# One core, a Mamba block with a mixture of experts: sums of h1's two normalizations from accumulating additions, squares on ScalarE

## The chip, the cores and the metric

One core of a Trainium2 chip runs the whole program. The metric is the device time in microseconds. The program was run three times; its median is what the change is measured against.

## What is computed

The input x is 8 x 1024 tokens of 256 channels. It is normalized (xn, eps 1e-5). Two branches work on xn and their results are added to x. All is fp32.

```python
x = L0_attn_x
xn = _layernorm(x, axis=-1)
x = x + _L0_attn_ref(xn, ...) + _L0_ffn_ref(xn, ...)

# _L0_attn_ref
h = _mamba(x, in_proj_w, conv_w, conv_b, x_proj_w, dt_proj_w, dt_proj_b, A_log, D, out_proj_w)
h = _ln(h + x, ln1_w, ln1_b)
f = jnp.einsum('bld,ed->ble', h, ffn_w1) + ffn_b1
f = jnp.where(f >= 0, f, SLOPE * f)
f = jnp.einsum('ble,de->bld', f, ffn_w2) + ffn_b2
return _ln(f + h, ln2_w, ln2_b)
```

`_mamba` is a selective scan over time with 512 inner channels and 16 states: h = exp(dt A) h + dt B x, y = sum over states of C h. `_ln` takes mean and variance over the 256 channels of a token, with eps 1e-12. `_L0_ffn_ref` routes each token to 2 of 8 experts of width 128 with GELU. The change concerns the two `_ln` of the first branch: the tile they work on is `h1` (in the profile: hres).

## The kernel before, in words

**Blocks and slots.** The tokens are cut into 16 blocks of 512 (two to a sequence). A block's scan has 16 states x 4 groups of 128 channels = 64 steps, and each step is a slot. Every engine has its own program, in which `weave` walks over the slots: at a slot it first issues `main(slot)`, then whatever the side streams (`pre`, `attn`, `moe`, `gates`, `experts`, ...) have due there. A stream says when with `yield at + n`: the work behind it is issued at slot n or, where n is smaller than the stream's last one, at once. Order in an engine is thus written by hand; between engines it is semaphores. While block c is scanned, `pre(c + 1)` prepares the next block, `moe(c)` runs the experts, and `attn(c - 1)` finishes the block before (its `at` is `STEPS * (c + 1)`). So the last block's attn work has no scan beside it: it is the tail.

**Main work of a slot s.** ScalarE makes the decay `dA` of step s + 3 (LA, L793) with Exp into one of three PSUM banks (NDA), so it waits until the scan that last used the bank is done; steps 29 and 30 (S_OWN) have tiles of their own in SBUF and are made at slot 25. GpSimd makes the products `bu` (L987), two steps at a time and two pairs ahead (LU), in three buffers. VectorE runs the scan (L613), `hrows`, with the state carried over in odd blocks. TensorE turns the result of step s - 4 (`turn`, L374), four transposes into one of two banks `hT`. VectorE adds C times it to y (`add_up`, L625) at slot s - 5; one state of 16 goes over ScalarE and GpSimd (`term`, L802, L1003).

**The post work on h1, `attn(c)`.** GpSimd multiplies y by SiLU(z); TensorE transposes and projects into `side_ps` (in the tail into other free banks, too). VectorE adds xn (L732) at slots 14 and 24, each time two of four 256-wide rows of tokens (512 columns), and signals `s_hres`. `stats` (L716, L722) issues four BN_STATS at slots 25 and 26 and four BN_AGGR at 27. GpSimd's `rsqrt` (L1089 to L1094) at slot 26 makes the scale and shift with four small instructions. ScalarE's `normalize` (L910) applies them at slots 28 and 29. TensorE transposes h1 (L533, slots 31 and 33), ScalarE moves it to `h1T` (hresT, L936), then come F1 (L541), the leaky ReLU into `fT` (L942), and F2 with the residual (L550, L553). VectorE adds fb2 (L741) at slots 47 and 52, statistics follow at 52, 52, 54, rsqrt at 55, normalize at 56 and 57. GpSimd multiplies by ln2 and adds the rest (L1108, L1114); SyncE stores the block.

**Beside it.** `pre` (for blocks from 2 on) takes its own sum and squares on ScalarE (L824, L831), each an ACTIVATE with a second row ACTIVATION_READ_ACCUMULATOR. At slot 25 ScalarE runs GELU (L973) and SiLU of xs (L869), each with a table load, at slot -1 SiLU of z (L923), at 44 Softplus (L887).

## Time and profile before

| | |
|---|---|
| time, median of 3 runs | 2204.45 us (2200.06 to 2204.61) |
| profiled execution | 2203.69 us, span 2201.9 us |
| granted TensorE clock | 0.949 |
| instructions | 29349 |
| GpSimd waiting for the aggregations (L1089 <- L722) | 52.0 us, 17 times, 27.5 the longest |
| TensorE waiting for a y update (L374 <- L625) | 142.1 us, 121 times |

The span runs from the first to the last instruction of the profiled execution; its own time lies 1.8 us above it. Busy shares are of the span. A wait names what came last. In a timeline a row has a start, a duration and, where there is one, the idle time before it with its releaser; equal neighbours are merged (x4).

### The profile page before, as it was taken

The page shows a single profiled execution, that of the slowest core. Times are in us where ns is not written, and L with a number is a line of the kernel's source. Part 1 is how long each engine was busy: PE and PEld are TensorE (multiplying, and loading weights), DVE is VectorE, ACT ScalarE, POOL GpSimd, SP SyncE. Part 2 cuts the span into 40 slices and gives each one's busy share as a digit, 9 for nine tenths or more (in the row PEclk, how much of TensorE's full clock was granted, in tenths as well). Part 3 has the DMA queues.
Part 4 walks back from the last instruction along what each step waited for, and adds up shares of the span by engine and source line. Part 5 has one row for each costly group of instructions (what it writes and reads, how often), then busy time and mean ns, then how long its engine had stood idle before and what let it go on. Part 6 is the DMA issues. An engine that isn't in the chain of part 4 may idle for free.

```text
span 2201.9 us, 29349 instructions
## 1 busy us (share of the span) xinstructions
PE 1915.9 (87%) x9526; PEld 1336.4 (61%) x9526; DVE 2094.1 (95%) x2701; ACT 1557.9 (71%) x2407; POOL 1850.6 (84%) x1510
## 2 busy tenths in 40 slices
PE   7779798998989899897988979899897989989795
PEld 5346475765648566574765648566574756647564
DVE  4899999999999999999999999999999999999991
ACT  5666777768677776867778677776867767686641
POOL 4687898978989798997989889898898979898871
PEclk8899999999999999999999999999999999999898
DMA  4211212222122222212222222222212122221210
GB/s 155 61 60 44 86 52 62 72 68 87 55 76 64 67 73 65 90 53 66 64 69 82 61 75 70 60 71 69 84 56 71 58 77 73 63 82 51 74 45 10
DMA packets 103896, 149.86 MB, mean 68 GB/s; under 512 B 10936, under 2 KB 53568, under 8 KB 103616
## 3 DMA queue, kind: packets, MB, share of 16 engines
q1 hardware_dynamic: 103744, 147.99, 22.0%
q8 instruction: 76, 1.25, 0.2%
q14 instruction: 76, 0.62, 0.1%
HBM read 138.78 MB, written 9.18 MB: 67 GB/s over the span
## 4 chain that ended last, share of the span: by engine, by line
DVE 40%; PE 26%; issue 15%; POOL 12%; ACT 6%; DVEq 0%; DMA 0%; POOLq 0%; SPq 0%; ACTq 0%
DVE hrows L613 22%; DVE y L625 12%; POOL bu L987 8%; PE hT L374 5%; PE moe_ps L589 4%; PE side_ps L541 3%; PE side_ps L550 3%; DVE pre_ps L689 3%; PE side_ps L486 3%; PE pre_ps L460 2%; ACT dA_ps L793 1%; POOL hid L1154 1%; PE pre_ps L445 1%; PE pre_ps L437 1%; POOL xs L1082 1%
## 5 line engine op out<-in xcount | busy, mean ns | idle before, releaser
L987 POOL TENSOR_TENSOR bu<-xs,bbc 128x1024 f32<-128x1024 f32 x512 | 1222.9, 2394 | 137.1 <-DVE hrows L613 125.5
L793 ACT ACTIVATE dA_ps<-dt,alog_s 128x512 f32<-128x512 f32 x992 | 677.3, 688 | 474.2 <-DVE hrows L613 468.8
L374 PEld LDWEIGHTS hT<-ident,hrows 128*128 128x128 f32 x4096 | 496.7, 146 | 417.5 <-DVE y L625 157.9
L374 PE MATMUL hT<-ident,hrows 128*128 128x128 f32 x4096 | 619.0, 284 | 144.1 <-DVE y L625 142.1
L625 DVE SCALAR_TENSOR_TENSOR y<-hT,cT,y 128x512 f32<-128x512 f32 x960 | 699.0, 728 | 32.4 <-PE hT L374 30.0
L613 DVE TENSOR_TENSOR_SCAN hrows<-dA_ps,carry,bu 128x512 f32<-128x512 f32 x496 | 629.1, 1272 | 0.0
L613 DVE TENSOR_TENSOR_SCAN hrows<-dA_ps,bu 128x512 f32<-128x512 f32 x496 | 598.7, 1212 | 3.9 <-ACT dA_ps L793 3.4
L568 PE MATMUL moe_ps<-xnT,m1w 128*128 128x512 f32 x512 | 247.1, 605 | 30.0 <-ACT hid L959 30.0
L589 PE MATMUL moe_ps<-m2w,hid 128*128 128x256 f32 x1024 | 239.4, 379 | 0.0
L589 PEld LDWEIGHTS moe_ps<-m2w,hid 128*128 128x128 f32 x1024 | 190.8, 190 | 23.9
L1154 POOL TENSOR_TENSOR hid<-hid,grow 128x512 f32<-128x512 f32 x128 | 169.8, 1332 | 1.0 <-DMA grow<-g_rows 1.0
L568 PEld LDWEIGHTS moe_ps<-xnT,m1w 128*128 128x128 f32 x512 | 87.9, 192 | 100.4 <-issue 62.3
L541 PE MATMUL side_ps<-hresT,f_s 128*128 128x512 f32 x244 | 120.5, 617 | 17.4 <-ACT yT L942 15.6
L486 PE MATMUL side_ps<-win_s,xnT 128*128 128x512 f32 x256 | 120.8, 594 | 0.0
L426 PE MATMUL pre_ps<-xnT,win_s 128*128 128x512 f32 x244 | 117.6, 605 | 1.5 <-DVE xs L689 0.8
L550 PE MATMUL side_ps<-f_s,yT 128*128 128x256 f32 x496 | 117.6, 380 | 0.8 <-ACT yT L942 0.8
L1003 POOL TENSOR_TENSOR y<-y,term 128x512 f32<-128x512 f32 x64 | 80.7, 1272 | 41.2 <-ACT term L802 41.2
L505 PE MATMUL side_ps<-wout_s,yT 128*128 128x256 f32 x496 | 114.8, 379 | 0.7 <-ACT yT L928 0.7
L959 ACT ACTIVATE hid<-moe_ps,mb_s 128x512 f32<-128x512 f32 x128 | 87.1, 680 | 39.9 <-PE moe_ps L568 38.2
L505 PEld LDWEIGHTS side_ps<-wout_s,yT 128*128 128x128 f32 x496 | 90.6, 190 | 11.3 <-ACT yT L928 0.9
L550 PEld LDWEIGHTS side_ps<-f_s,yT 128*128 128x128 f32 x496 | 89.4, 190 | 11.5 <-ACT yT L942 1.8
L689 DVE SCALAR_TENSOR_TENSOR pre_ps<-xpad,wconv_s,pre_ps 128x512 f32<-128x512 f32 x122 | 90.9, 745 | 1.6 <-ACT pre_ps L855 1.6
(192 smaller groups left out, 2436.6 us busy)
## 6 DMA issues: line engine op xcount, KB each, us to landing
bbc<-b_rows SPq DMA_DIRECT2D x256, 256.0 KB, 3.3
grow<-g_rows SPq DMA_DIRECT2D x128, 256.0 KB, 3.4
m1w<-in_m SPq DMA_DIRECT2D x128, 128.0 KB, 2.0
xn<-in_x SPq DMA_DIRECT2D x16, 512.0 KB, 5.0
xres<-in_x SPq DMA_DIRECT2D x16, 512.0 KB, 5.0
out_y<-hres SPq DMA_DIRECT2D x15, 512.0 KB, 3.2
win_s<-in_win SPq DMA_DIRECT2D x1, 1024.0 KB
f_s<-in_f SPq DMA_DIRECT2D x2, 512.0 KB, 5.3
```

The lines of the kernel that those rows point to most:

```text
L374: t = pe.transpose(hT[i % NHT][:, g * P:(g + 1) * P], hrows[:, (q * G + g) % NH, j * P:(j + 1) * P], ident[:, :])
L486: t = pe.matmul(side_ps[:, :], xnT[c % 2][:, k, j * P:(j + 1) * P], win_s[:, k, DI:2 * DI], start=(k == 0), stop=(k == K - 1))
L505: t = pe.matmul(post_bank(c, 2 * r)[:, j % 2 * DM:(j % 2 + 1) * DM], yT[:, g, j * P:(j + 1) * P], wout_s[:, g, :], start=(g == 0), stop=(g ...
L541: t = pe.matmul(post_bank(c, m)[:, :], f1_s[:, k, m * P:(m + 1) * P], h1T[:, k, :], start=(k == 0), stop=(k == K - 1))
L550: t = pe.matmul(post_bank(c, j - j % 2)[:, j % 2 * DM:(j % 2 + 1) * DM], fT[:, m, j * P:(j + 1) * P], f2_s[:, m, :], start=(m == 0), stop= ...
L568: t = pe.matmul(moe_ps[:, :], m1w[i % NM1][:, k, :], xnT[c % 2][:, k, :], start=(k == 0), stop=(k == K - 1))
L589: t = pe.matmul(bank, hid[:, ex, j * P:(j + 1) * P], m2w[ex][:, :], start=False, stop=(ex == E - 1))
L613: dve.tensor_tensor_scan(hrows[:, s % NH, :], dA_tile(s), bu[s // 2 % NBU][:, s % 2, :], 0.0 if first else carry[:, n, g:g + 1], ALU.mult, ...
L625: dve.scalar_tensor_tensor(out=y[c % 2][:, j, :], in0=hT[i % NHT][:, :], scalar=cT[c % 2][:, j, n:n + 1], in1=y[c % 2][:, j, :], op0=ALU.m ...
L793: act.activation(dA_tile(s), dt[c % 2][:, g, :], ACT.Exp, scale=nega[:, g, n:n + 1]).then_inc(s_dA, 1)
L987: pool.tensor_tensor(bu[i % NBU][:, :, :], xs[c % 2][:, 2 * half:2 * half + 2, :], bbc[q % NBB][:, :].unsqueeze(1).to_broadcast([P, 2, T]) ...
L1154: pool.tensor_tensor(hid[:, ex, :], hid[:, ex, :], grow[i % 2][:, :], ALU.mult).then_inc(s_mg, 1)
```

## The change

`stats` goes. VectorE's four 512-wide additions of a block become eight 256-wide `scalar_tensor_tensor` instructions, which add and also give the sum over the 256 channels (`accum_out`) into `post_sum`. GpSimd makes minus the mean from it (`s_nm`). ScalarE takes the squares of h1 minus the mean with their sums (`s_sq`), four instructions, into `h1T` as a place for the unused output. GpSimd's `rsqrt` then needs three instructions more (variance plus eps, power, shift). Slots on all engines are set anew: the addition goes from 14, 24 to 13, 26 and from 47, 52 to 47, 53; -mean stands at 28 and 55, the squares at 29 and 55, rsqrt at 30 and 57, normalize at 32, 33 and 58, 59, TensorE's transposes of h1 at 33 and 35. The tiles post_st and post_mv and the semaphore s_postst are replaced by post_sum, post_nm, post_sq, s_nm and s_sq. The rest of the diff are slots.

```diff
@@ -186,11 +186,11 @@
-        S_INP, S_DT, S_SOFT, S_SKIP = (5, 9, 16, 23), (35, 38, 39, 41), 44, (43, 46, 48, 50)
-        S_GT, S_GELU = (23, 25), 25
+        S_INP, S_DT, S_SOFT, S_SKIP = (5, 9, 16, 23), (34, 36, 37, 41), 44, (43, 46, 48, 50)
+        S_GT, S_GELU = (19, 25), 25
         S_OWN = tuple(S_GELU + LA + 1 + i for i in range(2))
-        S_YT, S_OUT, S_F1, S_F2 = (6, 7, 15, 17), (11, 9, 20, 22), (36, 37, 40, 42), (44, 46, 48, 51)
-        S_M1, S_GATE, S_M2 = (5, 7, 10, 12, 13, 15, 17, 18), (27, 31, 32, 37, 37, 40, 46, 51), (53, 52, 56, 58, 61, 63, 65, 66)
+        S_YT, S_OUT, S_F1, S_F2 = (6, 7, 15, 17), (11, 9, 20, 22), (37, 39, 41, 43), (45, 46, 48, 51)
+        S_M1, S_GATE, S_M2 = (6, 8, 10, 12, 13, 15, 17, 18), (27, 33, 28, 36, 37, 45, 46, 51), (53, 52, 55, 57, 61, 63, 65, 66)
         assert S_M1[-1] < S_GT[0] < S_GT[1] <= S_GELU
@@ -324,13 +324,13 @@
-                yield STEPS * (c - 1) + 33
+                yield STEPS * (c - 1) + 34
                 w.wait_ge(s_brows, c + 1)
-                yield STEPS * (c + 1) + 66
+                yield STEPS * (c + 1) + 69
                 w.wait_ge(s_resid, 2 * c + 2)
@@ -432,7 +432,7 @@
-                        yield at + 29 + g
+                        yield at + 30 + g
                     w.wait_ge(s_xs, xs_done(c, g))
@@ -460,7 +460,7 @@
-                yield at + 51
+                yield at + 52
                 w.wait_ge(s_yin, J * (c + 1))
@@ -478,7 +478,7 @@
-                    yield at - 11 + 2 * j
+                    yield at - 10 + 2 * j
                     w.wait_ge(s_yin, J)
@@ -524,7 +524,7 @@
-                    yield at + 31 + 2 * k
+                    yield at + 33 + 2 * k
                     w.wait_ge(s_hn, 2 * c + 1)
@@ -650,7 +650,7 @@
-                    yield at - 8 - early(c)
+                    yield at - 10 - early(c)
                     w.wait_ge(s_x[b], 16)
@@ -706,41 +706,31 @@
                     yield 5
                     logits()
 
-            def stats(n, slots):
-
-                for r in range(2):
-                    yield slots[r]
-                    w.wait_ge(s_hres, 2 * n + r + 1)
-                    w.wait_ge(s_postst, 2 * n)
-                    for j in (2 * r, 2 * r + 1):
-                        t = dve.bn_stats(post_st[:, j, :], h1[:, j, :])
-                t.then_inc(s_postst, 1)
-                yield slots[2]
-                w.wait_ge(s_postst, 2 * n + 1)
-                w.wait_ge(s_postrs, 4 * n)
-                for j in range(J):
-                    t = dve.bn_aggr(post_mv[:, j, :], post_st[:, j, :])
-                t.then_inc(s_postst, 1)
-
             def attn(c):
                 b, at = c % 3, STEPS * (c + 1)
                 for r in range(2):
-                    yield at + (14, 24)[r]
+                    yield at + (13, 26)[r]
                     w.wait_ge(s_omm, 2 * c + r + 1)
                     w.wait_ge(s_out, 16 * c)
                     w.wait_ge(s_xn, c + 1)
-                    dve.tensor_tensor(h1[:, 2 * r:2 * r + 2, :], post_bank(c, 2 * r)[:, :].rearrange("p (j d) -> p j d", j=2),
-                                      xn[b][:, 2 * r:2 * r + 2, :], ALU.add).then_inc(s_hres, 1)
-                yield from stats(2 * c, (at + 25, at + 26, at + 27))
+                    w.wait_ge(s_nm, 2 * c)
+                    for j in (2 * r, 2 * r + 1):
+                        t = dve.scalar_tensor_tensor(
+                            out=h1[:, j, :], in0=post_bank(c, 2 * r)[:, j % 2 * DM:(j % 2 + 1) * DM], scalar=1.0, in1=xn[b][:, j, :],
+                            op0=ALU.mult, op1=ALU.add, accum_out=post_sum[:, j:j + 1])
+                    t.then_inc(s_hres, 1)
                 for r in range(2):
-                    yield at + (47, 52)[r]
+                    yield at + (47, 53)[r]
                     w.wait_ge(s_f2mm, 2 * c + r + 1)
                     w.wait_ge(s_h1tr, K * (c + 1))
                     w.wait_ge(s_hn, 2 * c + 1)
                     w.wait_ge(s_wrest, N_WREST)
-                    dve.tensor_tensor(h1[:, 2 * r:2 * r + 2, :], post_bank(c, 2 * r)[:, :].rearrange("p (j d) -> p j d", j=2),
-                                      fb2_s[:, :].unsqueeze(1).to_broadcast([P, 2, DM]), ALU.add).then_inc(s_hres, 1)
-                yield from stats(2 * c + 1, (at + 52, at + 52, at + 54))
+                    w.wait_ge(s_nm, 2 * c + 1)
+                    for j in (2 * r, 2 * r + 1):
+                        t = dve.scalar_tensor_tensor(
+                            out=h1[:, j, :], in0=post_bank(c, 2 * r)[:, j % 2 * DM:(j % 2 + 1) * DM], scalar=1.0, in1=fb2_s[:, :],
+                            op0=ALU.mult, op1=ALU.add, accum_out=post_sum[:, j:j + 1])
+                    t.then_inc(s_hres, 1)
 
             def finish():
 
@@ -765,7 +755,7 @@
-                yield at + 10
+                yield at + 15
                 w.wait_ge(s_gem, c + 1)
@@ -817,13 +807,13 @@
-                    yield at - 16
+                    yield at - 17
                     w.wait_ge(s_x[b], 16 * (c // 3 + 1))
-                    yield at - 12
+                    yield at - 11
                     w.wait_ge(s_presum, c - 1)
@@ -832,14 +822,14 @@
-                    yield at - 4 + r - early(c)
+                    yield at - 3 + r - early(c)
                     w.wait_ge(s_prers, 6 * c + 4)
-                    yield at + 2 * k
+                    yield at + 1 * k
                     w.wait_ge(s_tr, K * c + k + 1)
@@ -903,9 +893,17 @@
 
             def normalize(n, at):
 
+                yield at - 3
+                w.wait_ge(s_nm, n + 1)
+                w.wait_ge(s_sq, n)
+                w.wait_ge(s_f2mm, 2 * ((n + 1) // 2))
+                for j in range(J):
+                    t = act.activation(h1T[:, j // 2, j % 2 * DM:(j % 2 + 1) * DM], h1[:, j, :], ACT.Square,
+                                       bias=post_nm[:, j:j + 1], accum_out=post_sq[:, j:j + 1])
+                t.then_inc(s_sq, 1)
                 for r in range(2):
                     yield at + r
-                    w.wait_ge(s_postrs, 4 * (n + 1))
+                    w.wait_ge(s_postrs, 3 * (n + 1))
                     for j in (2 * r, 2 * r + 1):
                         t = act.activation(h1[:, j, :], h1[:, j, :], ACT.Identity,
                                            bias=post_mr[:, j:j + 1], scale=post_rs[:, j:j + 1])
@@ -927,10 +925,11 @@
-                yield from normalize(2 * c, at + 28)
+                yield from normalize(2 * c, at + 32)
                 for k in range(K):
-                    yield at + 33 + 2 * k
+                    yield at + 34 + 2 * k
                     w.wait_ge(s_h1tr, K * c + k + 1)
+                    w.wait_ge(s_sq, 2 * c + 1)
                     w.wait_ge(s_f2mm, 2 * c)
@@ -941,11 +940,11 @@
-                yield from normalize(2 * c + 1, at + 56)
+                yield from normalize(2 * c + 1, at + 58)
 
-                yield at + 8
+                yield at + 7
                 w.wait_ge(s_gd, c + 1)
@@ -1033,11 +1032,11 @@
-                    yield at - 15
+                    yield at - 16
                     w.wait_ge(s_presum, c - 1)
-                yield at - 5 - early(c)
+                yield at - 8 - early(c)
                 w.wait_ge(s_xn, c)
@@ -1063,7 +1062,7 @@
-                yield at - 11
+                yield at - 12
                 w.wait_ge(s_conv, (DC - 1) * G * c)
@@ -1083,25 +1082,30 @@
 
             def rsqrt(n, at):
 
+                yield at - 2
+                w.wait_ge(s_hres, 2 * (n + 1))
+                w.wait_ge(s_postrs, 3 * n)
+                pool.tensor_scalar(post_nm[:, :], post_sum[:, :], -1.0 / DM, 1.0, ALU.mult, ALU.mult).then_inc(s_nm, 1)
                 yield at
-                w.wait_ge(s_postst, 2 * (n + 1))
+                w.wait_ge(s_sq, n + 1)
                 w.wait_ge(s_hn, n)
-                pool.tensor_scalar(post_ve[:, :], post_mv[:, :, 1], 1e-12, 1.0, ALU.add, ALU.mult).then_inc(s_postrs, 1)
-                w.wait_ge(s_postrs, 4 * n + 1)
-                pool.tensor_scalar(post_mr[:, :], post_mv[:, :, 0], -1.0, 1.0, ALU.mult, ALU.mult).then_inc(s_postrs, 1)
+                pool.tensor_scalar(post_ve[:, :], post_sq[:, :], 1.0 / DM, 1e-12, ALU.mult, ALU.add).then_inc(s_postrs, 1)
+                w.wait_ge(s_postrs, 3 * n + 1)
+                w.wait_ge(s_ms, N_MS)
                 pool.tensor_tensor(post_rs[:, :], post_ve[:, :], mhalf[:, :], ALU.pow).then_inc(s_postrs, 1)
-                w.wait_ge(s_postrs, 4 * n + 3)
-                pool.tensor_tensor(post_mr[:, :], post_mr[:, :], post_rs[:, :], ALU.mult).then_inc(s_postrs, 1)
+                w.wait_ge(s_postrs, 3 * n + 2)
+                w.wait_ge(s_nm, n + 1)
+                pool.tensor_tensor(post_mr[:, :], post_nm[:, :], post_rs[:, :], ALU.mult).then_inc(s_postrs, 1)
 
             def attn(c):
                 p, at = c % 2, STEPS * (c + 1)
-                for j, z_at in enumerate((4, 3, 8, 8)):
+                for j, z_at in enumerate((4, 5, 9, 10)):
                     yield at + z_at
                     w.wait_ge(s_szm, c + 1)
                     wait_added(w, J * DS * (c + 1) - J + j)
                     pool.tensor_tensor(y[p][:, j, :], y[p][:, j, :], gz[:, j, :], ALU.mult).then_inc(s_yz, 1)
-                yield from rsqrt(2 * c, at + 26)
-                yield from rsqrt(2 * c + 1, at + 55)
+                yield from rsqrt(2 * c, at + 30)
+                yield from rsqrt(2 * c + 1, at + 57)
                 for r in range(1 if c == NC - 1 else 0, 2):
                     yield at + 63 + r
                     w.wait_ge(s_hn, 2 * c + 2)
@@ -1116,13 +1120,13 @@
-                yield at - 6
+                yield at - 3
                 w.wait_ge(s_prers, 6 * (c + 1))
-                yield at + 4
+                yield at + 2
                 w.wait_ge(s_ginv, 2 * (c + 1))
@@ -1131,16 +1135,16 @@
-                yield at + 5
+                yield at + 4
                 w.wait_ge(s_gtop, c + 1)
-                yield at + 7
+                yield at + 5
                 w.wait_ge(s_gex, c + 1)
-                yield at + 16
+                yield at + 19
                 w.wait_ge(s_gsum, 2 * (c + 1))
```

## Rows read from the trace of the kernel before

**Rows 1.** The page, part 1: busy time, share of the span, instructions of each engine.

```profile
PE 1915.9 (87%) x9526; PEld 1336.4 (61%) x9526; DVE 2094.1 (95%) x2701; ACT 1557.9 (71%) x2407; POOL 1850.6 (84%) x1510
```

**Rows 2.** Windows: stretch, its length, busy us and instructions per engine, clock, DMA.

```profile
600.00:1600.00 1000.00, 889.33 (x4479) 619.62 (x4479) 987.49 (x1265) 745.40 (x1156) 877.08 (x709) 0.96 0.23 70
```

**Rows 3.** Waits of VectorE, whole run: us in total, times, longest.

```profile
DVE y L625 <- PE hT L374: 30.0, 68, 2.5
...
DVE hrows L613 <- ACT dA_ps L793: 3.4, 4, 1.4
```

**Rows 4.** Waits for VectorE's scans, whole run.

```profile
ACT dA_ps L793 <- DVE hrows L613: 468.8, 491, 6.4
...
POOL bu L987 <- DVE hrows L613: 125.5, 82, 4.5
```

**Rows 5.** Timeline of VectorE, second h1 statistics: start, us, line, tiles.

```profile
1075.97 0.68 DVE L741 TENSOR_TENSOR hres<-side_ps,fb_s 128x512 f32<-128x512 f32 x1
1076.57 1.40 DVE L716 BATCH_NORM_STATS2 post_st<-hres 128x6 f32<-128x256 f32 x4
1077.88 0.21 DVE L703 COPY cT<-pre_ps 128x64 f32<-128x64 f32 x1
```

**Rows 6.** The same timeline, around the first aggregations.

```profile
1028.02 0.37 DVE L722 BATCH_NORM_AGGREGATE post_mv<-post_st 128x2 f32<-128x6 f32 x4
1028.31 1.25 DVE L613 TENSOR_TENSOR_SCAN hrows<-dA_ps,carry,bu 128x512 f32<-128x512 f32 x1
```

**Rows 7.** Groups of VectorE by form: count | busy us, mean ns | idle before.

```profile
L625 DVE SCALAR_TENSOR_TENSOR y<-hT,cT,y 128x512 f32<-128x512 f32 x960 | 699.0, 728 | 32.4 <-PE hT L374 30.0
...
L716 DVE BATCH_NORM_STATS2 post_st<-hres 128x6 f32<-128x256 f32 x128 | 46.0, 412 | 0.0
...
L741 DVE TENSOR_TENSOR hres<-side_ps,fb_s 128x512 f32<-128x512 f32 x31 | 21.2, 684 | 23.0 <-PE side_ps L553 22.4
...
L722 DVE BATCH_NORM_AGGREGATE post_mv<-post_st 128x2 f32<-128x6 f32 x128 | 11.8, 155 | 0.1
...
L697 DVE TENSOR_TENSOR xs<-xs,dt 128x512 f32<-128x512 f32 x4 | 4.2, 1082 | 5.2 <-ACT dt L887 5.2
```

**Rows 8.** Timeline of ScalarE: squares of xn with their readers.

```profile
1076.08 0.50 ACT L831 ACTIVATE own<-xn,pre_nm 128x256 f32<-128x256 f32 x1
1076.48 0.19 ACT L831 ACTIVATION_READ_ACCUMULATOR own<-xn,pre_nm 128x1 f32 x1
1076.57 0.49 ACT L831 ACTIVATE own<-xn,pre_nm 128x256 f32<-128x256 f32 x1
```

**Rows 9.** Timeline of ScalarE, slots 25 to 29 of the same block.

```profile
1020.60 0.68 ACT L793 ACTIVATE dA_ps<-dt,alog_s 128x512 f32<-128x512 f32 x1
...
1024.32 3.71 ACT L973 ACTIVATE hid<-hid 128x2048 f32<-128x2048 f32 x2
...
1032.57 0.69 ACT L793 ACTIVATE dA_ps<-dt,alog_s 128x512 f32<-128x512 f32 x1
1033.20 1.08 ACT L910 ACTIVATE hres<-hres,post_mr,post_rs 128x256 f32<-128x256 f32 x2
```

**Rows 10.** Timeline of VectorE: scans 31, 32, 33 and y behind 31.

```profile
1034.11 1.27 DVE L613 TENSOR_TENSOR_SCAN hrows<-dA_ps,carry,bu 128x512 f32<-128x512 f32 x1
1035.92 0.75 DVE L625 SCALAR_TENSOR_TENSOR y<-hT,cT,y 128x512 f32<-128x512 f32 x1 [0.55 <-PE hT L374]
1036.59 1.27 DVE L613 TENSOR_TENSOR_SCAN hrows<-dA_ps,carry,bu 128x512 f32<-128x512 f32 x1
...
1038.42 1.27 DVE L613 TENSOR_TENSOR_SCAN hrows<-dA_ps,carry,bu 128x512 f32<-128x512 f32 x1
```

**Rows 11.** Timeline of GpSimd: the first and last instruction of rsqrt.

```profile
1028.48 0.20 POOL L1089 TENSOR_SCALAR post_ve<-post_mv 128x4 f32<-128x4 f32 x1 [1.29 <-DVE post_mv L722]
...
1030.02 0.20 POOL L1094 TENSOR_TENSOR post_mr<-post_mr,post_rs 128x4 f32<-128x4 f32 x1
```

**Rows 12.** Timeline of TensorE: the four matmuls of one turn.

```profile
1030.26 1.12 PE L374 MATMUL hT<-ident,hrows 128*128 128x128 f32 x4 [0.92 <-DVE y L625]
```

More of the change, by code:

```diff
@@ L129, in build_block @@
             sb(n, [P, J]) for n in ("pre_ve", "pre_rs", "pre_mr", "pre_q", "pre_sum", "pre_nm", "pre_sq"))
-        post_st, post_mv = sb("post_st", [P, J, 6]), sb("post_mv", [P, J, 2])
-        post_ve, post_rs, post_mr = (sb(n, [P, J]) for n in ("post_ve", "post_rs", "post_mr"))
+        post_sum, post_nm, post_sq, post_ve, post_rs, post_mr = (
+            sb(n, [P, J]) for n in ("post_sum", "post_nm", "post_sq", "post_ve", "post_rs", "post_mr"))
         scrap = sb("scrap", [P, 1])
@@ L170, in build_block @@
              "dt", "u"))
-        (s_zmm, s_zt, s_szm, s_yz, s_ytr, s_yT, s_omm, s_hres, s_postst, s_postrs, s_hn, s_aff, s_h1tr, s_h1T, s_f1mm,
+        (s_zmm, s_zt, s_szm, s_yz, s_ytr, s_yT, s_omm, s_hres, s_nm, s_sq, s_postrs, s_hn, s_aff, s_h1tr, s_h1T, s_f1mm,
          s_fT, s_f2mm, s_resid, s_last) = (sem(n) for n in (
-             "zmm", "zt", "szm", "yz", "ytr", "yT", "omm", "hres", "postst", "postrs", "hn", "aff", "h1tr", "h1T",
+             "zmm", "zt", "szm", "yz", "ytr", "yT", "omm", "hres", "nm", "sq", "postrs", "hn", "aff", "h1tr", "h1T",
              "f1mm", "fT", "f2mm", "resid", "last"))
```

## The prediction

> **What bounds the kernel now.** I read the page's busy shares first: VectorE 95%, TensorE 87%, GpSimd 84%, ScalarE 71% [rows 1]. A share over the whole span mixes the pipeline's filling and draining with its middle, so the windows come next: between 600 and 1600 us VectorE is busy 987.49 of 1000 us [rows 2]. Then the waits, from both sides. In the whole run VectorE waits 30.0 us for the transposes of the turns and 3.4 us for decays [rows 3]; ScalarE waits 468.8 us for VectorE's scans, because it may be only three decay banks ahead, and GpSimd waits 125.5 us for them [rows 4]. So VectorE sets the pace of a block (64 slots, some 137 us), and a microsecond taken off it in the middle is a microsecond off the time, 15 times over (the sixteenth h1 work runs in the tail, behind the last scan), as long as the others keep up. Last came the timeline of one block, for what an instruction costs from its start to the next start; durations overlap a little and say too much.
>
> **What VectorE gives up, per block.** A 512-wide addition starts 0.60 us before what follows it, and four BN_STATS take 1.31 us up to the next instruction, 0.33 each [rows 5]; four BN_AGGR take 0.29 us [rows 6]. A block has four additions (2.40), eight statistics (2.62) and eight aggregations in two groups of four (0.58): **5.60 us**. The whole-run groups fit: 128 statistics, 46.0 us busy [rows 7].
>
> **What VectorE gets.** Eight 256-wide scalar_tensor_tensor instructions with an accumulated sum. No row shows a VectorE accumulation. One input is PSUM and one SBUF, as in the additions and in the y updates (mean 684 and 728 ns at 512 [rows 7]). The body at 256 columns: the addition's 0.60 less half its stream; BN_STATS at 256 columns gives 0.33 outright [rows 5]. The sum has to be read out by something. On ScalarE, where the same thing shows, a square of 256 columns starts 0.49 us before the next, its reader included (a row of 0.19, of which 0.09 shows) [rows 8]. A small VectorE instruction steps 0.29/4 = 0.07 us when it overlaps [rows 6] and lasts 0.16 (155 ns mean [rows 7]). Lower end: 0.33 + 0.07 = 0.40. Upper end: nothing overlaps. 256 columns fewer take 684 - 412 = 272 ns off (addition against BN_STATS), so y's dearer form would last 728 - 272 = 456 ns; with a reader of 155 ns that is 0.61, and 0.57 with BN_STATS' 412 ns for the body. I go to 0.60. I take **0.42**, 0.33 plus the 0.09 that ScalarE's reader shows, as that is the nearest row of a reader. Eight cost 3.36, so VectorE wins 5.60 - 3.36 = 2.24 us a block, **33.6 us** over 15. At 0.40 it is 36.0, at 0.60 only 12.0.
>
> Here a rule speaks against the change. The rows show VectorE starting an instruction 0.08 before the one ahead has ended (0.68 long, next start 0.60 later [rows 5]). The Trainium skill, VectorE: DVE Perf Modes, section The DRAIN you can't avoid, has the next operation wait until the pipeline is empty, and advises to lower the count of operations; by it eight bodies and eight readers are serial, 0.42 + 0.155 = 0.575 each, and the gain would be 5.60 - 4.60 = 1.00 us a block, 15 us in all. The row disagrees for plain instructions, so I keep that as a rival and not as the sum.
>
> **What ScalarE gets.** Four squares of 256 columns with readers, twice a block: 4 x 0.49 = 1.96 us each time [rows 8], 3.9 us a block, and no table switch, as the same function runs between decays in pre today. In total it is affordable: 468.8 us of waiting for scans over 16 blocks is 29 us a block. The place matters. At slot 25 ScalarE goes into a backlog: decay 28 starts at 1020.60, two GELU halves, SiLU and tables follow, and decay 31 starts only at 1032.57; VectorE's scan 31 starts at 1034.11 [rows 9, 10]. That margin, 0.85 us once decay 31 has finished, shrinks, since VectorE now leaves out 2 x 0.66 + 0.29 = 1.61 us there and adds two new instructions at slot 26 (0.84): scan 31 wants its decay at 1033.3, and it is ready at 1033.25. Nothing is lost in a block with carry, some 0.3 in one without (its scans are 0.06 shorter). The squares at slot 29 come behind decay 32, end near 1035.8, and decay 33 is then ready at 1036.5 for a scan near 37.0. So the squares are covered, barely. The second group (slot 55) stands two slots behind the pre squares (slot 53), and the normalization moves to 58 and 59, just ahead of the xn normalization (61, 62) and SiLU of z (63), where decays also run late. I put 0.3 us a block on these places together; bounds are 0 and two whole groups, 3.9.
>
> **What GpSimd gets.** It has four small instructions for each normalization as before (-mean moves ahead of the wait, scaled from the sum). But it now waits twice: at slot 28 (55) for h1's sums, at slot 30 (57) for the squares. Behind the second wait stand bu products and expert products. In the row block it went into this work at 1028.48 and was through by 1030.17 [rows 11]; now it cannot start before 1035.8, ends near 1037.4, and idles some 1.8 us in between. It idles 125.5/16 = 8 us a block for scans today [rows 4], and its bu products are issued two pairs of slots ahead, so I charge nothing; bounds are 0 and 2 x 1.8 = 3.6 us a block, if that lead were gone.
>
> **What TensorE meets.** The transposes of h1 go from slots 31, 33 to 33, 35, but ScalarE's normalization goes from 28, 29 to 32, 33, so they sit in the same slot. TensorE is in order: turn 30, for the y update behind scan 35, stands behind that wait. Scan 33 ends, decay 36 (0.63) and half the normalization (two of 0.49) take 1.6 us [rows 9], the transposes and the turn, four matmuls each, another 2.2 to 2.4 [rows 12]; VectorE comes for the result two slots later, 2 x 1.83 = 3.66 us [rows 10]. With the hops between engines that is a stall of 0.3 to 0.9 in place of the 0.55 that the row block shows at scan 31 [rows 10]. I charge 0.4 us a block more. The other moved slots (input projections, dt, F1, F2, gates, logits, expert products, output DMA at 69 in place of 66) issue the same instructions. The bridge at slots 0 to 2 is covered by the SiLU backlog that is there already; the out DMA lands before h1 is written at slot 13. Zero, with this cover.
>
> **Tail.** There nothing hides the chain. Before: four statistics and four aggregations, 1.31 + 0.37 = 1.7 us [rows 5, 6]. After: sums come with the addition (some 0.3 more than one plain addition), then -mean on GpSimd and a hop (0.4), squares (2.0), then the old chain less one small instruction. About +1 each for two normalizations: **+2 us**.
>
> **Sum.** 33.6 gained, 0.7 x 15 = 10.5 given back as stalls, 2 in the tail: -21 us. The profiled execution took 2203.7 us, span 2201.9, and lies 0.8 below the median of the runs; 2203.7 - 21 = 2182.6, say **2182**. What a measurement of this kernel can tell from no change is 0.2%, 4.4 us.
>
> **Rivals.**
> A, no new stall: the slots fit, as the moves after 25 each follow their producers. 2203.7 - 34 + 2 = 2172, with the 0.40 price 2169. For it: ScalarE's 29 us of slack; against: no margin is left at scan 31 [rows 9, 10]. Chance 0.18.
> B, the reader is not overlapped (0.57 to 0.60): gain 12 to 16, stalls 10.5, tail 2: 2200 to 2204, no change. A slower VectorE also eases the margins, so perhaps 2195. Chance 0.13.
> C, slower: ScalarE starves the scans. Place: slots 29 to 33 and 55 to 63, where squares, two normalizations and SiLU come together, and GpSimd's new wait holds the normalization that holds decay 36 or 62. Price: each delay of decays beyond the margin is VectorE idle one for one. Turning point: 2.1 us a block; if both groups of squares are exposed, 3.9, the time is 2203.7 - 34 + 58 + 2 = 2230; midway between the turning point and that, 3.0 a block, it is 2217. For it: margins of 0 to 1.5 us; against: two decays in hand absorb 3.66 us. Chance 0.12.
> D, accumulation runs at half rate: 0.27 us more for 256 columns, 0.69 each, gain 0.1 a block: 2203.7 - 1 + 12 = 2214. Two-SBUF-input work on VectorE does cost that (1082 ns mean at 512 against 728 [rows 7]), but the new instructions have a PSUM input. The Trainium skill, Vector Engine (DVE) Microarchitecture Reference, section Points that are easy to get wrong, says that this instruction shape with two fp32 SBUF sources runs at half throughput, no port being left for the accumulator; by its condition it doesn't strike here. Chance 0.05.
> That the change does not do what it says (statistics left in VectorE's stream): the diff deletes both, no chance is kept.
>
> **Numbers.** Forecast 0.52, A 0.18, B 0.13, C 0.12, D 0.05. The forecast's own range, prices 0.40 to 0.48 and stalls 0.3 to 1.2 a block, is 2172 to 2194. The range for 8 in 10 reaches to A below and B above: 2167 to 2205. Faster by more than 0.2%: forecast, A, and a third of B, 0.74; within 0.2%, the rest of B: 0.09; slower, C and D: 0.17.
>
> **What would show it.** L716 and L722 gone from VectorE; 128 new 256-wide instructions stepping 0.42 in its timeline, with readers; VectorE busy some 35 us less; its waits for turns up from 30.0 to about 36, for decays from 3.4 to about 8; 128 squares on ScalarE, its wait for scans down from 468.8 to about 370; GpSimd waiting for squares. Wrong if the new instruction steps 0.57 (B) or 0.69 (D), or if VectorE's waits for decays exceed 30 us (C).

## The result: 2241.22 us, slower by 1.7%

The kernel after takes 2241.22 us (median of four runs, 2240.53 to 2241.89), beside 2204.22 (2200.06 to 2204.61) for the kernel before: a ratio of 1.0172, 95% interval 1.0155 to 1.019. The forecast was 2182, the range 2167 to 2205. The sign and the size are wrong. The profiled execution has a span of 2238.7 us, against 2201.9.

The page and the window of the middle come first, as in [rows 1, 2]:

```profile
PE 1958.2 (87%) x9526; PEld 1355.5 (61%) x9526; DVE 2098.5 (94%) x2637; ACT 1606.5 (72%) x2663; POOL 1845.5 (82%) x1510
```

```profile
600.00:1600.00 1000.00, 892.25 (x4357) 613.33 (x4355) 972.32 (x1213) 749.71 (x1246) 858.13 (x700) 0.93 0.21 68
```

VectorE was to have some 35 us less work. It is busy 4.4 us **more** than before, in 64 fewer instructions, and idle 140.2 us in place of 107.8 (span less busy). So 36.8 us of span are two things: work that did not shrink, and 32.4 us of new waiting. VectorE's groups by form show what happened to the work:

```profile
L613 DVE TENSOR_TENSOR_SCAN hrows<-own,bu 128x512 f32<-128x512 f32 x16 | 50.5, 3156 | 0.0
L613 DVE TENSOR_TENSOR_SCAN hrows<-own,carry,bu 128x512 f32<-128x512 f32 x16 | 43.4, 2712 | 0.0
L730 DVE SCALAR_TENSOR_TENSOR hres<-side_ps,fb_s 128x256 f32<-128x256 f32 x62 | 23.7, 420 | 29.8 <-PE side_ps L553 29.8
L718 DVE SCALAR_TENSOR_TENSOR hres<-side_ps,xn 128x256 f32<-128x256 f32 x62 | 23.5, 417 | 5.9 <-PE side_ps L505 5.9
L730 DVE DVE_READ_ACCUMULATOR hres<-side_ps,fb_s 128x1 f32 x62 | 5.2, 83 | 0.0
```

The new instructions (L718, L730) are cheaper than forecast, as the section on the prediction shows. But the 32 scans of steps 29 and 30, whose decays lie in the SBUF tiles `own`, take 93.9 us, some 2.9 us each. They are called the own scans from here on. These are the same two groups before the change, which [rows 7] left out:

```profile
L613 DVE TENSOR_TENSOR_SCAN hrows<-own,bu 128x512 f32<-128x512 f32 x16 | 26.9, 1679 | 0.0
L613 DVE TENSOR_TENSOR_SCAN hrows<-own,carry,bu 128x512 f32<-128x512 f32 x16 | 23.1, 1441 | 0.0
```

That is 50.0 us, so this line alone takes 43.9 us more, and eats all that leaving out the statistics had given. All the other scans are as they were (median 1274 ns with the carry, 496 of them, in both kernels). The timeline of VectorE shows the two beside their neighbours: start, duration.

```profile
1039.00 1.27 DVE L613 TENSOR_TENSOR_SCAN hrows<-dA_ps,carry,bu 128x512 f32<-128x512 f32 x1
...
1040.83 2.82 DVE L613 TENSOR_TENSOR_SCAN hrows<-own,carry,bu 128x512 f32<-128x512 f32 x1
1043.58 0.72 DVE L625 SCALAR_TENSOR_TENSOR y<-hT,cT,y 128x512 f32<-128x512 f32 x1
1044.22 2.96 DVE L613 TENSOR_TENSOR_SCAN hrows<-own,carry,bu 128x512 f32<-128x512 f32 x1
```

And the timeline of GpSimd in the same stretch:

```profile
1040.17 2.40 POOL L986 TENSOR_TENSOR bu<-xs,bbc 128x1024 f32<-128x1024 f32 x1
1042.50 1.15 POOL L1088 TENSOR_SCALAR post_nm<-post_sum 128x4 f32<-128x4 f32 x1
1043.74 2.36 POOL L986 TENSOR_TENSOR bu<-xs,bbc 128x1024 f32<-128x1024 f32 x1
...
1047.78 0.20 POOL L1092 TENSOR_SCALAR post_ve<-post_sq 128x4 f32<-128x4 f32 x1 [1.69 <-ACT hresT L901]
```

Read the two as one. A product of GpSimd was under way from 1040.17 to 1042.57. The scan that starts at 1040.83 ends at 1043.65, 1.1 us after the product: nearly all of its 1.27 us of work was done only once the product was over. The four numbers of -mean, started at 1042.50 while the scan ran, take 1.15 us in place of the 0.20 of post_ve, and end with it. At 1043.74 GpSimd is first, with the next product, and the scan of 1044.22 again ends 1.1 us behind it. The two exclude each other. All other scans read their decay from PSUM, and no such rows stand there: the longest of those 992 takes 1.28 us, though GpSimd is busy 82% of the span. The Trainium skill, SBUF — State Buffer, section Who interferes with whom, states the rule: a VectorE instruction with two SBUF inputs contends with a GpSimd instruction that reads SBUF, and the port pair that the two share is an exclusive lock; "Issue order, not op shape, decides who blocks." The trace agrees, in both orders: here the scan stands back, and below the product does.

Before the change GpSimd did its rsqrt just ahead of the two scans, until 1030.22 [rows 11]. What followed, in the timelines of VectorE and of GpSimd of the kernel before:

```profile
1030.12 1.28 DVE L613 TENSOR_TENSOR_SCAN hrows<-own,carry,bu 128x512 f32<-128x512 f32 x1
...
1031.95 1.59 DVE L613 TENSOR_TENSOR_SCAN hrows<-own,carry,bu 128x512 f32<-128x512 f32 x1
```

```profile
1030.17 2.29 POOL L1154 TENSOR_TENSOR hid<-hid,grow 128x512 f32<-128x512 f32 x1
```

Scan 29 was first, by 0.05 us, and kept its 1.28; GpSimd's product, 1.27 us where it is alone (median of the 128 of this line), was held back to 2.29; scan 30 lost only 0.3. Now rsqrt comes at 1047.78, behind both scans, and GpSimd is inside its long bu products when they start.

Of the 32.4 us of idle time, VectorE's waits name these (in total, times, longest), to be held against [rows 3]:

```profile
DVE y L625 <- PE hT L374: 42.4, 82, 2.5
DVE hres L730 <- PE side_ps L553: 29.8, 16, 23.6
DVE cT L703 <- PE pre_ps L471: 8.1, 15, 0.7
DVE hres L740 <- ACT hres L908: 6.2, 1, 6.2
...
DVE pre_ps L689 <- ACT pre_ps L845: 5.4, 16, 1.6
...
DVE hrows L613 <- ACT dA_ps L783: 4.6, 6, 1.4
```

Turns for y are up by 12.4, C's transpose (cT) by 7.7 from 0.4, the fb2 addition by 7.4 from 22.4 (it waited once before, in the tail, and now 16 times), the convolution of the next block (L689) by 3.8, the normalization of the tail by 2.2, decays only by 1.2. That is 34.7, a little more than the 32.4, as waits elsewhere shrank.

### The profile page after: what moved, and what is told of

The parts are those of the page before. It is cut to its first block, busy times and chain, and to the rows that moved or that the text cites. A ratio compares the mean times of both kernels' runs of the same rounds, so it can differ in the third digit from the quotient of the medians.

```text
span 2238.7 us, 29589 instructions
## 1 busy us (share of the span) xinstructions
PE 1958.2 (87%) x9526; PEld 1355.5 (61%) x9526; DVE 2098.5 (94%) x2637; ACT 1606.5 (72%) x2663; POOL 1845.5 (82%) x1510
## 4 chain that ended last, share of the span: by engine, by line
DVE 39%; PE 22%; issue 17%; ACT 10%; POOL 10%; DVEq 0%; DMA 0%; POOLq 0%; SPq 0%
DVE hrows L613 23%; DVE y L625 13%; POOL bu L986 5%; PE moe_ps L589 5%; PE hT L374 4%; ACT dA_ps L783 3%; POOL y L1002 3%; PE side_ps L486 3%; PE pre_ps L426 2%; PE side_ps L550 2%; DVE pre_ps L689 2%; ACT dt L877 1%; PE moe_ps L568 1%; ACT y L892 1%; PE pre_ps L460 1%
## 5 line engine op out<-in xcount | busy, mean ns | idle before, releaser
L374 PE MATMUL hT<-ident,hrows 128*128 128x128 f32 x4096 | 636.8, 287 | 167.5 <-DVE y L625 164.0
L374 PEld LDWEIGHTS hT<-ident,hrows 128*128 128x128 f32 x4096 | 504.3, 148 | 448.5 <-issue 184.0
L625 DVE SCALAR_TENSOR_TENSOR y<-hT,cT,y 128x512 f32<-128x512 f32 x960 | 697.3, 727 | 42.4 <-PE hT L374 42.4
L613 DVE TENSOR_TENSOR_SCAN hrows<-dA_ps,bu 128x512 f32<-128x512 f32 x496 | 598.1, 1212 | 4.5 <-ACT dA_ps L783 3.6
L1158 POOL TENSOR_TENSOR hid<-hid,grow 128x512 f32<-128x512 f32 x128 | 162.9, 1285 | 0.2 <-DMA grow<-g_rows 0.2
L426 PE MATMUL pre_ps<-xnT,win_s 128*128 128x512 f32 x244 | 134.5, 679 | 20.1 <-DVE glog L668 19.0
L1002 POOL TENSOR_TENSOR y<-y,term 128x512 f32<-128x512 f32 x64 | 80.8, 1274 | 40.9 <-ACT term L792 40.9
L689 DVE SCALAR_TENSOR_TENSOR pre_ps<-xpad,wconv_s,pre_ps 128x512 f32<-128x512 f32 x122 | 91.3, 749 | 5.5 <-ACT pre_ps L845 5.4
```

The source lines that it names most:

```text
L374: t = pe.transpose(hT[i % NHT][:, g * P:(g + 1) * P], hrows[:, (q * G + g) % NH, j * P:(j + 1) * P], ident[:, :])
L426: t = pe.matmul(side_bank(c, g)[:, :], win_s[:, k, g * P:(g + 1) * P], xnT[t2][:, k, :], start=(k == 0), stop=(k == K - 1))
L613: dve.tensor_tensor_scan(hrows[:, s % NH, :], dA_tile(s), bu[s // 2 % NBU][:, s % 2, :], 0.0 if first else carry[:, n, g:g + 1], ALU.mult, ...
L625: dve.scalar_tensor_tensor(out=y[c % 2][:, j, :], in0=hT[i % NHT][:, :], scalar=cT[c % 2][:, j, n:n + 1], in1=y[c % 2][:, j, :], op0=ALU.m ...
L1158: pool.tensor_tensor(hid[:, ex, :], hid[:, ex, :], grow[i % 2][:, :], ALU.mult).then_inc(s_mg, 1)
```

## Experiments

T1, the theory: the loss is the exclusion of scans 29 and 30 and GpSimd's products, in the places that the moved chain gave them. T2, the rival: ScalarE's squares, or new waits by the moved slots of the other engines. All ratios are to the kernel before, with 95% intervals.

**Is it the second SBUF input?** The scans of steps 29 and 30 read, in place of `own`, the bank of step 28, so the kernel leaves out their own decays and y is not the right one:

```diff
-dve.tensor_tensor_scan(hrows[:, s % NH, :], dA_tile(s), ...)
+dve.tensor_tensor_scan(hrows[:, s % NH, :],
+    dA_tile(s - 1 - S_OWN.index(r) if r in S_OWN else s), ...)
```

> The changed kernel, but VectorE's scans 29 and 30 of each block read the PSUM bank that holds the decay of step 28 in place of the SBUF tiles own (ScalarE still makes those), so their two streams are PSUM and SBUF like all other scans; the values of y are therefore not the reference's. Theory T1 (a scan with two SBUF inputs and a GpSimd product exclude each other): the 32 scans last 1.21 to 1.27 us in place of 2.98 and 2.82 median, so VectorE gets back about 32 x 1.6 = 50 us; some of it turns into waits for decays; time 2195 to 2205. Theory T2 (the loss sits in TensorE's later results: turns, fb2 additions, cT): the two long scans only fill time in which VectorE would wait anyway; time stays within 10 us of 2241.

2194.06 us, ratio 0.9964 (0.9951 to 0.9977). The 32 scans now stand in the groups of all the others, where none is over 1.24 us without the carry and 1.28 with it:

```profile
L613 DVE TENSOR_TENSOR_SCAN hrows<-dA_ps,carry,bu 128x512 f32<-128x512 f32 x512 | 650.4, 1276 | 5.0 <-ACT dA_ps L783 4.0 <-POOL bu L986 0.2
L613 DVE TENSOR_TENSOR_SCAN hrows<-dA_ps,bu 128x512 f32<-128x512 f32 x512 | 620.2, 1217 | 12.0 <-ACT dA_ps L783 11.0 <-issue 0.3
```

VectorE's busy time falls by 53.1 us to 2045.4; 46.6 us of it reach the span (2192.1), while waits for decays rise from 4.6 to 15.1. Beside the place of that operand only the release of the bank moved with it, so the exclusion is shown, and without it the change is a small gain. TensorE's mean granted clock is no rival: it is 0.949 before, 0.928 after and 0.939 here, so this kernel is faster than the one before at a lower clock.

**Is it the moved chain alone?** The kernel before, with its own statistics, and only this:

```diff
-yield from rsqrt(2 * c, at + 26)
-yield from normalize(2 * c, at + 28)
+yield from rsqrt(2 * c, at + 30)
+yield from normalize(2 * c, at + 32)
```

and TensorE's and ScalarE's slots behind them (31 to 33, 33 to 34).

> The kernel before, with nothing but the first normalization's chain moved: rsqrt from slot 26 to 30, normalize from 28 to 32, TensorE's transposes of h1 from 31, 33 to 33, 35, hresT from 33, 35 to 34, 36. Statistics stay as they are. T1: GpSimd runs bu products beside scans 29 and 30, whose sum rises from 50.0 us to about 90; time about 2240. T2 and the prediction's reasons (the squares' cost is the matter): under 2215, and own scans stay at 50 us.

2242.9 us, 1.0182 (1.0165 to 1.0199): the whole loss, with no sum, no square and no other slot of the change in it. VectorE's groups and GpSimd's timeline:

```profile
L613 DVE TENSOR_TENSOR_SCAN hrows<-own,bu 128x512 f32<-128x512 f32 x16 | 44.1, 2757 | 0.0
...
L613 DVE TENSOR_TENSOR_SCAN hrows<-own,carry,bu 128x512 f32<-128x512 f32 x16 | 36.8, 2302 | 0.0
```

```profile
1047.57 2.35 POOL L987 TENSOR_TENSOR bu<-xs,bbc 128x1024 f32<-128x1024 f32 x1 [1.16 <-DVE hrows L613]
1049.89 1.10 POOL L1089 TENSOR_SCALAR post_ve<-post_mv 128x4 f32<-128x4 f32 x1
```

80.9 us for the 32, 30.9 more than before, and waits for turns 38.5 in place of 30.0. Of the loss of 39 us the own scans are 30.9 and the turns 8.5; the own scans were expected at 90.

**All of the change's slots, but with BN_STATS and without squares.**

> The changed kernel's slots with BN_STATS and BN_AGGR, additions of 512 columns, and no squares (statistics at 26, 26, 28 and 53, 53, 55). It tells the slots from the sums. T1: own scans are as long as in the changed kernel (near 94 us), and VectorE has its 43 us of statistics back: 2270 to 2290. If the squares and GpSimd's second wait make the loss, the slots alone give 2204 to 2215.

2238.14 us, 1.0155 (1.0128 to 1.0182). The slots alone carry the loss again. The time misses the 2270 to 2290 expected, as VectorE does its full old work here (busy 2119.6), but the own scans take 74.2 us and not 93.9, and the waits for turns are 26.4. How long they are hangs on how VectorE and GpSimd happen to meet.

**Other places for TensorE's gates**, to see whether a small shift of another engine moves the meeting:

```diff
-S_GATE = (27, 33, 28, 36, 37, 45, 46, 51)
+S_GATE = (29, 29, 33, 36, 37, 45, 46, 51)
```

> The changed kernel with the expert products of GpSimd at slots 29, 29, 33 in place of 27, 33, 28, so that two 1.27 us products stand where a 2.36 us bu product stood beside scan 30. T1: scan 29 may still meet bu 16, scan 30 meets the end of an expert product; own scans fall from 93.9 us in sum to some 60 to 75, time 2205 to 2225. T2: no change beyond 5 us from 2241.

2226.14 us, 1.01 (1.0076 to 1.0125), 1 us above the range of T1. Eight of the nine runs lie between 2222.78 and 2231.58, and the ninth, the profiled one, at 2204.46; in it the own scans take 62.0 us, as T1 said. Whether they take more in the eight others is not shown, since only this run has a trace.

**The change without the exclusion** (the run is called v_ps below). The decays of steps 29 and 30 go to two PSUM banks that are free just then, with the waits that this needs, and the second h1 addition stands at slot 24:

```diff
-return own[r - S_OWN[0]][:, :]
+return (side_ps, moe_ps)[r - S_OWN[0]][:, :]
...
+if r == S_OWN[1]:
+    w.wait_ge(s_gTf, c + 1)
+elif c:
+    w.wait_ge(s_hres, 4 * c - 2)
```

TensorE waits for scan 30 before the h1 transposes and the second product of the experts.

> The changed kernel with the decays of steps 29 and 30 written to PSUM banks that are free there (side_ps and moe_ps) in place of the SBUF tiles, and the second h1 addition at slot 24 in place of 26 so that side_ps is free. Same result as the reference. T1: as when the two scans read PSUM (2194 us): no long scans, some waits for decays; 2188 to 2200. If the order of GpSimd alone mattered: over 2230.

2193.73 us, 0.9953 (0.9938 to 0.9968), faster than both kernels, and with the whole computation kept. The page, and VectorE's timeline of one block:

```profile
PE 1945.8 (89%) x9526; PEld 1352.1 (62%) x9526; DVE 2043.0 (93%) x2637; ACT 1600.5 (73%) x2663; POOL 1818.7 (83%) x1510
```

```profile
1021.63 1.28 DVE L616 TENSOR_TENSOR_SCAN hrows<-side_ps,carry,bu 128x512 f32<-128x512 f32 x1
...
1023.46 1.27 DVE L616 TENSOR_TENSOR_SCAN hrows<-moe_ps,carry,bu 128x512 f32<-128x512 f32 x1
...
1026.24 1.28 DVE L616 TENSOR_TENSOR_SCAN hrows<-dA_ps,carry,bu 128x512 f32<-128x512 f32 x1 [0.86 <-ACT dA_ps L786]
```

Scans 29 and 30 are plain now, and scan 31 waits 0.86 us for its decay, which stands behind the GELU and SiLU. Such a wait stands at scan 31 in 15 of the 16 blocks, 17.3 of the 21.2 us of waits for decays. In the changed kernel none stands there: its long scans had hidden that the prediction's margin at scan 31 was gone.

**What are the sums worth by themselves?** Two controls. The first puts the decays of 29 and 30 into PSUM in the kernel before; the second, the control meant from here on, has v_ps's slots with the statistics of before and no squares.

> The kernel before with the decays of steps 29 and 30 in side_ps and moe_ps in place of SBUF tiles. T1: the two groups of own scans, 50.0 us in sum for 32, fall to 39.8 (1.21 to 1.27 each): 2192 to 2197, and it shows how much of the exclusion was already in the kernel before. Rival: it was free there, 2203.

2200.68 us, 0.9987 (0.9977 to 0.9996): own scans fall from 50.0 to 39.9, and 6.2 of the 10 come back as waits for turns (36.2). The scans came out as expected, but the time lies between the two ranges.

> The kernel with decays 29 and 30 in PSUM and the changed slots (2193.7 us), but with BN statistics, 512-wide additions and no squares. It measures what the sums and squares are worth once no scan has two SBUF inputs. The prediction's sum (VectorE gives up 5.60 us and gets 8 x 0.34 = 2.72, as the new instruction steps 0.34, less what ScalarE's backlog at scan 31 takes back, some 1 us a block): 25 to 35 us slower, 2218 to 2230. Rival (the squares eat the gain): 2190 to 2205.

2201.92 us, 0.9992 (0.9982 to 1.0001), span 2199.0. The expectation of 2218 to 2230 missed, and the time lies in the range of its rival. Its page and waits, and then v_ps's waits:

```profile
PE 1941.2 (88%) x9526; PEld 1346.5 (61%) x9526; DVE 2083.2 (95%) x2701; ACT 1547.8 (70%) x2407; POOL 1819.7 (83%) x1510
```

```profile
DVE y L628 <- PE hT L374: 26.9, 32, 2.4
...
DVE hrows L616 <- ACT dA_ps L796: 5.0, 5, 1.4
```

```profile
DVE y L628 <- PE hT L374: 36.0, 72, 2.2
...
DVE hrows L616 <- ACT dA_ps L786: 21.2, 20, 1.5
```

With the slots the same, the sums take 40.2 us of work off VectorE (2083.2 to 2043.0), and 8.2 us off the time. 30.9 come back as idle time: 16.2 for decays, 9.1 for turns, the rest mostly in the tail.

**Which part of ScalarE's work makes the decay late?** Two cuts of v_ps. The first has no squares in the first normalization:

```diff
+if n % 2 == 0:
+    t = act.activation(post_sq[:, :], post_nm[:, :], ACT.Square)
-for j in range(J):
+for j in range(J if n % 2 else 0):
```

> The same kernel of 2193.7 us with the first group of squares left out: one ACTIVATE of 4 columns stands for four of 256, so the first normalization's variance is not computed and the output differs. If the squares starve the scans (the prediction's rival C, at slots 29 to 33): waits for decays fall from 21.2 us by 10 or more, time 2175 to 2184. If it is the GELU and SiLU backlog ahead of decay 31, which the squares stand behind: waits for decays stay above 15 us, time 2188 to 2195.

2189.04 us, 0.9937 (0.9922 to 0.9952). The waits for decays stay at 21.2 us, to the tenth. The median is 4.7 us lower, but the runs of the two kernels overlap (2187.61 to 2191.88 here, 2191.5 to 2194.56 in v_ps) and the profiled spans are equal (2190.1 and 2189.7): these squares cost 5 us at most, and not through decays. The second cut leaves the squares and shortens one half of the GELU ahead of decay 31, `part = part[:, 0:1, 0:8]`:

> The kernel of 2193.7 us with the second half of GELU cut to 8 columns of one expert (experts 4 to 7 pass without GELU, so the output differs), 1.6 us less for ScalarE ahead of decay 31. Theory: the lead of two decays and two extra ones is used up by the backlog of GELU, SiLU and table loads; waits for decays fall from 21.2 to about 5 us and the time by 10 to 16, 2178 to 2184. Rival (TensorE takes it back as waits for turns): waits for decays fall, the time stays within 4 us.

2178.64 us, 0.9886 (0.987 to 0.9903).

```profile
DVE hrows L616 <- ACT dA_ps L786: 3.6, 4, 1.4
```

The decays' waits fall to 3.6 us and the time by 15.1 us against v_ps. So the backlog at slot 25, ahead of decay 31, takes back about half of the 32 us of VectorE's work that did not become time. The control has the same backlog and waits only 5.0 us for decays: it is VectorE that now comes sooner.

**The other moved slots.** The prediction took them as free, yet cT, fb2 and L689 wait in the changed kernel. First all suspects undone at once, in the kernel after (C's transpose at 51, the fb2 addition at 48, the first expert projections at 5 and 7), and the same in v_ps:

> The changed kernel with only those three slots altered, own scans still from SBUF. T2: 2216 to 2228, own scans still near 94 us in sum. Rival (these waits are only what the long scans leave elsewhere): 2238 or more.

2255.65 us, 1.0236 (1.022 to 1.0251): a miss, slower still. The waits for cT are gone and fb2's are down to the tail's 24.3, but turns wait 53.5 and decays 20.0.

> The kernel above, and three of the moved slots set back or later: the transposes for cT at 51 in place of 52, the h1 addition behind F2 at 48 in place of 47, the first two expert projections at 5 and 7 in place of 6 and 8. T2 (each of these waits, 7.7 us at cT, 6.2 at the addition, some 11 at slot 8 or 9, comes from a slot set too close behind its producer): 15 to 25 us under the kernel above, 2165 to 2182. Rival: VectorE meets the same waits a slot later, 2188 or more.

2214.1 us, 1.0051 (1.0034 to 1.0067): the same miss, turns 51.1, decays 36.6. So one of the three does harm. One at a time, on v_ps:

> The same kernel of 2193.7 us with only the first two expert projections set back from slots 6 and 8 to 5 and 7. The three slots altered together made it 20 us slower; if this one carries that, 2205 or more; if not, within 4 us of 2194.

2193.04 us, 0.9954 (0.9939 to 0.9968), no difference.

> The same kernel of 2193.7 us with only the transposes for cT set back from slot 52 to 51. The wait at cT (8.1 us) goes; if TensorE then waits itself ahead of turn 47, the y update behind scan 52 waits instead, as in the kernel with three slots altered: 2198 or more; if that loss came from the other two slots, 2184 to 2190.

2194.52 us, 0.996 (0.9945 to 0.9975). The wait for cT falls from 8.1 to 2.1 us, and turns wait 42.4 in place of 36.0: what is taken away at one wait appears at the next. The time lies between the two ranges.

> The kernel of 2193.7 us (decays 29 and 30 in PSUM) with only the first fb2 addition moved from slot 47 to 48. The three slots together cost 20 us, the other two nothing (2193.0 and 2194.5). So this one should give 2208 to 2216. Rival: the three only cost together, 2188 to 2198.

2214.23 us, 1.005 (1.0035 to 1.0065): the fb2 addition, one slot later (`(47, 53)` to `(48, 53)`), costs 20.5 us. The waits of TensorE and of VectorE, and TensorE's timeline:

```profile
PE side_ps L552 <- DVE hres L733: 23.9, 15, 1.6
```

```profile
DVE hrows L616 <- ACT dA_ps L786: 36.6, 33, 1.4
```

```profile
1068.11 1.99 PE L552 MATMUL side_ps<-f_s,yT 128*128 128x256 f32 x8 [1.64 <-DVE hres L733]
```

TensorE's third piece of F2 needs the bank that this addition reads, and TensorE, in order, holds the turns behind it. With that piece moved to slot 49 as well:

> The same with the third piece of F2 moved from slot 48 to 49 as well. Theory: F2's third piece overwrites the bank that the addition reads and waits for it, so with both at 48 TensorE stands still until VectorE has come to slot 48, and then its turns and the skip products come late; one slot apart the cost is gone, 2188 to 2198. Rival (the statistics' chain behind it is what is late): 2205 or more.

2202.79 us, 0.9998 (0.9989 to 1.0007). TensorE's wait is gone and turns are back at 37.4 (49.4 with the piece at 48), which explains 11.4 of the 20.5 us. The time lies between the two ranges, as the waits for decays stay at 36.7. Of these, 16.3 us stand at scan 48, one in each of 15 blocks, where v_ps has 0.6. The timelines of ScalarE and VectorE show why, first in v_ps:

```profile
1057.80 1.91 ACT L786 ACTIVATE dA_ps<-dt,alog_s 128x512 f32<-128x512 f32 x3
```

```profile
1057.83 0.42 DVE L733 SCALAR_TENSOR_TENSOR hres<-side_ps,fb_s 128x256 f32<-128x256 f32 x1 [0.33 <-PE side_ps L555]
...
1058.53 1.28 DVE L616 TENSOR_TENSOR_SCAN hrows<-dA_ps,carry,bu 128x512 f32<-128x512 f32 x1
```

And with the addition at 48 and the piece at 49:

```profile
1063.86 1.91 ACT L786 ACTIVATE dA_ps<-dt,alog_s 128x512 f32<-128x512 f32 x3
```

```profile
1064.59 1.28 DVE L616 TENSOR_TENSOR_SCAN hrows<-dA_ps,carry,bu 128x512 f32<-128x512 f32 x1 [1.03 <-ACT dA_ps L786]
...
1066.43 0.42 DVE L733 SCALAR_TENSOR_TENSOR hres<-side_ps,fb_s 128x256 f32<-128x256 f32 x1
```

The first of ScalarE's three decays is that of scan 48. It stands behind Softplus (slot 44) and two table loads, and scan 48 starts some 0.7 us after it in both kernels. At slot 47 the addition, with its wait of 0.33, took time in which VectorE would otherwise have waited; at 48 VectorE waits 1.03 us and does the addition afterwards. That is 0.7 us a block and 10.5 in 15, of the 11.5 by which the profiled spans differ (2201.2 and 2189.7). This is read from the rows, and no run tests it by itself.

## Why the prediction was wrong, step by step

**The new instructions** were sized on the dear side. They step 0.34 us and not 0.42, as this timeline of the kernel after shows:

```profile
1010.04 0.08 DVE L718 DVE_READ_ACCUMULATOR hres<-side_ps,xn 128x1 f32 x1
1010.04 0.42 DVE L718 SCALAR_TENSOR_TENSOR hres<-side_ps,xn 128x256 f32<-128x256 f32 x1
1010.38 0.08 DVE L718 DVE_READ_ACCUMULATOR hres<-side_ps,xn 128x1 f32 x1
1010.38 1.28 DVE L613 TENSOR_TENSOR_SCAN hrows<-dA_ps,carry,bu 128x512 f32<-128x512 f32 x1
```

Eight cost 2.72, so VectorE wins 5.60 - 2.72 = 2.88 us a block, 43 in 15 in place of 33.6 (between v_ps and its control VectorE's busy time differs by 40.2). Rival B (0.57 to 0.60) and rival D (0.69) are out. The reader starts together with the next instruction, so no pause for an empty pipeline stands between them, and the serial price that the prediction weighed as a rival, 0.575, did not come. The Trainium skill, VectorE: DVE Perf Modes, section The DRAIN you can't avoid, which the prediction cites for it, also says that a next operation that is not held starts earlier. The trace agrees with that: a step of 0.34 us for 0.42 of duration.

**The failed step** is "so I charge nothing", for GpSimd, with 0 to 3.6 us a block as the bounds. GpSimd's idle time was not the price. Its wait for squares is there (20.5 us, 17 times), and the lead of the bu products does absorb it. But the step asked only when GpSimd is **late**, and not what it does **at the same time** as VectorE. Moving rsqrt from slot 26 to 30 put 2.36 us products beside the two scans with two SBUF inputs. That move alone costs VectorE 30.9 us in these scans, all the new slots 24.2, and the whole change 43.9, 2.7 us a block. The evidence stood in the trace of before: the own scans took 1679 and 1441 ns there, well over the 1212 and 1272 of the plain ones. Rival D looked at two SBUF inputs, but as a slower rate of the new instructions, not as an exclusion with GpSimd, and not for the 32 old scans that have them.

**"Zero, with this cover"**, for the other moved slots, failed as well: waits for cT (+7.7), fb2 (+7.4, 6.2 of it in the middle) and L689 (+3.8). But they are no additive price: of the waits whose slots were put back, the one for cT gave nothing back, and the one for fb2, a slot later, cost 20.5 us.

**ScalarE** was right in its place and too cheap in its size. A square steps 0.50 us against 0.49 said (1045.63 to 1046.13, L901), and the decays' waits are 4.6 us in the changed kernel, below the 8 forecast, only because the long scans give ScalarE time. With plain scans they are 21.2 us, 16.2 above the control. That is 1.1 us a block against the 0.3 charged. Part of it is v_ps's own, whose h1 addition stands at slot 24, ahead of scan 25, and not at 26: with it at 26, in the first experiment, they are 15.1 us. It arises where the prediction saw no margin left, at scan 31, but from the GELU backlog and VectorE's earliness; the waits are the same without the first squares. Rival C had the sign right, but by luck: it named this wait, with 30 us as its mark, and 4.6 says that it is not what happened.

**TensorE** was charged 0.4 us a block, 6 us; the turns' waits rose by 12.4, and by 9.1 from the control to v_ps. Its reason, the transposes in the normalization's slot, is not borne out: the control has these slots and waits 26.9 us for turns, less than the 30.0 before. What in the sums and squares makes the turns later is not shown; without the first squares they wait 37.4. **The tail** was near: from the start of the last scan with a carry to the end of the span it takes 60.6 us before (2141.3 to 2201.9) and 60.8 after (2177.9 to 2238.7), though it was said to grow by 2.

The sum with the measured terms: -40.2 for the sums, +43.9 for the own scans, +0.7 of other work (the remainder), +32.4 of idle time make +36.8. Without the exclusion the same change gives 2193.73 with decays 29 and 30 in PSUM (2194.06 in the first experiment), 10 below the kernel before and still 12 above the forecast. Of the 10, the control has 2 (2201.92 against 2203.93 for the kernel before, measured beside it; its interval, 0.9982 to 1.0001, includes no change), and the sums 8. So the 12 lie in the sums: 9.3 us of span gained in place of 21.1, that is decays 11.7 more than charged, turns 3.1, the tail and smaller waits 3.6, less 6.6 for the cheaper instructions. A block takes 131 to 132 us in the middle (scan 29 at 1030.12 and again at 1161.01), not the 137 of the prediction, which is the span over 16; nothing in its sum hangs on that.

Left open: how the runs between 2204 and 2232 of one kernel differ, as only one has a trace, and what makes the turns later with the sums and squares. Scans 29 and 30 with their decay in PSUM and a shorter backlog at slot 25 with the full GELU were not tried together.

## What to carry to other kernels

When a step moves on one engine, list what then runs on the other engines **at the same moment**, and which tiles both read: an old instruction that nothing in the diff touches can double in time. Groups of one line by form, with shapes and tiles apart, show it beforehand: the same scan at 1.27 us and at 1.44 with another tile for its decay is a contention that is already there and can grow. A short addition, too, can be free because its engine would have waited there anyway, and cost its full time one slot later. And a microsecond taken off the busiest engine is worth one only until the next producer is late; here 40 us of work were worth 8, and the waits that a trace names are no list of what each repair gives back.
